# Quantised stage: how the normalised rows are transposed, and where values are evicted

## The diff under test

The turns on TensorE and both PSUM evictions behind them go. ScalarE normalises into one buffer and copies the upper bf16 part to `nat_h`; VectorE writes the lower part to `nat_l`; SyncE's queue transposes each by DMA into XTh and XTl, with the four loads of the LoRA "up" weights between the row tiles 4 to 7. The values and keys of batch 1 are evicted a few chunks earlier. The column sums of batch 1 stand behind quantised tile 3, not in front of tile 2. Later users of the same semaphores count eight more.

```diff
 (SyncE)
             sp.dma_start(LQW[:, :], lora_q).then_inc(lqw_in, 16)
-            load_weights(WT_AT["up"], 4)
+            def turn_rows(t):
+                for lo, part, made_part, landed in ((0, nat_h, nat_hi, hi_t[t]), (1, nat_l, nat_lo, lo_t[t])):
+                    sp.wait_ge(made_part, t + 1)
+                    sp.dma_start_transpose(out=per_tile((XTh, XTl)[lo])[:, :, t * P:(t + 1) * P], in_=part).then_inc(landed, 16)
+            for t in range(TT):
+                sp.wait_ge(xq_t[t], 16)
+            for t in range(TT):
+                turn_rows(t)
+                if t >= 4:
+                    load_weights(WT_AT["up"] + t - 4, 1)
             load_weights(WT_AT["org"], 8)
 (TensorE)
             def lora_query(b):
-                pe.wait_ge(t_lo, 2 * TB * (b + 1))
+                rows_in_place(1, range(b * TB, (b + 1) * TB))
...
             for t in range(2):
                 quantised_tile(t)
+            quantised_tile(2)
+            quantised_tile(3)
             pe.wait_ge(c_done, len(CHUNKS))
             column_sums(1)
-            quantised_tile(2)
-            pe.wait_ge(cb_done, 2)
-            turn_behind(0, 0)
-            quantised_tile(3)
-            turn_behind(1, 1)
             for t in range(4, TT - 1):
                 quantised_tile(t)
-                turn_behind(t - 2, t % 2)
             pe.wait_ge(cb_done, 4)
             pe.wait_ge(lqw_done, 1)
             lora_query(0)
             quantised_tile(TT - 1)
-            turn_behind(TT - 3, 1)
...
 (ScalarE)
-            chunks(26, 31)
+            chunks(26, 29)
             values_out(1)
-            chunks(31, 32)
+            chunks(29, 30)
             keys_out(1)
+            chunks(30, 32)
...
             def scale_rows(t):
                 root(TT + t, t % 2)
                 act.wait_ge(ln_bias, t + 1)
-                if t >= 2:
-                    act.wait_ge(turned, t - 1)
-                act.activation(xn[t % 2][:, :], X[:, t * D:(t + 1) * D], ACT.Identity, ...).then_inc(xn_done, 1)
+                if t > 0:
+                    act.wait_ge(nat_lo, t)
+                act.activation(xn[0][:, :], X[:, t * D:(t + 1) * D], ACT.Identity, ...).then_inc(xn_done, 1)
+                act.wait_ge(xn_done, TT + t + 1)
+                if t > 0:
+                    act.wait_ge(hi_t[t - 1], 16)
+                act.activation(nat_h, xn[0][:, :], ACT.Copy).then_inc(nat_hi, 1)
 (VectorE)
-            chunks(23, 31)
+            chunks(23, 27)
+            values_out(1)
+            chunks(27, 28)
+            keys_out(1)
             dve.wait_ge(rowq_done, TT)
             dve.tensor_scalar(rterm[:, :], ...).then_inc(rterm_done, 1)
-            values_out(1)
-            chunks(31, 32)
-            keys_out(1)
+            chunks(28, 30)
...
+            def lower_part(i):
+                t = i % TT
+                dve.wait_ge(nat_hi, i + 1)
+                if t > 0:
+                    dve.wait_ge(lo_t[t - 1], 16 * (i // TT + 1))
+                elif i == TT:
+                    dve.wait_ge(lo_t[TT - 1], 16)
+                dve.tensor_tensor(nat_l, xn[0][:, :], nat_h, ALU.subtract).then_inc(nat_lo, 1)

             def quantised_update(t):
...
-                statistics(TT + t, x_tile(t), t % 2, lambda: lo_parts(t - 2, t - 2) if t >= 2 else None)
+                statistics(TT + t, x_tile(t), t % 2)
+                if t > 0:
+                    lower_part(t - 1)
                 root_inverse(TT + t, t % 2)
...
             column_terms(0)
+            chunks(30, 32)
             quantised_update(0)
             quantised_update(1)
+            quantised_update(2)
             column_terms(1)
-            for t in range(TT):
-                dve.wait_ge(xq_t[t], 16)
-            quantised_update(2)
```

More of the change, by code:

```diff
@@ L267, in build @@
         lo_t = [sem(f"lo_t{t}") for t in range(TT)]
-        turned = sem("turned")
-        t_hi = sem("t_hi")
-        t_lo = sem("t_lo")
         lqw_hi = sem("lqw_hi")
@@ L492, in _ @@
                 if s == 0:
-                    sp.wait_ge(nat_lo, 2 * TT)
+                    sp.wait_ge(nat_lo, 3 * TT)
                     sp.wait_ge(abs_done, TT + 1)
@@ L713, in pair, with rows_in_place @@
                 return bank[2 * (m % 2)], bank[2 * (m % 2) + 1]
[L715 to L722, removed]
+            def rows_in_place(time, tiles):
+                for t in tiles:
+                    pe.wait_ge(hi_t[t], 16 * time)
+                    pe.wait_ge(lo_t[t], 16 * time)
             def quantised_tile(t):
@@ L793, in _ @@
             lora_spread(0)
-            turn_behind(TT - 2, 0)
             pe.wait_ge(cv_done, 2)
             lora_hidden(2)
-            turn_behind(TT - 1, 1)
             pe.wait_ge(h_lo, 1)
@@ L834, in token_tile @@
                 mm.then_inc(nat_mm, 1)
[L836 to L840, removed]
             def query_item(item, steps=()):
@@ L859, in first_queries @@
                 pe.wait_ge(wt_done, WT_AT["o"])
-                rows_in_place(1, range(TB))
+                rows_in_place(2, range(TB))
                 for item in range(Q_EARLY):
@@ L977, in _ @@
                 if item == Q_S:
-                    rows_in_place(1, range(TB, TT))
+                    rows_in_place(2, range(TB, TT))
                 if item == Q_TURN:
@@ L988, in gate_logits @@
             def gate_logits(b):
-                rows_in_place(2, range(b * TB, (b + 1) * TB))
+                rows_in_place(3, range(b * TB, (b + 1) * TB))
                 pe.wait_ge(rt_read, b)
@@ L1186, in rows_turned @@
                 if t > 0:
-                    act.wait_ge(hi_t[t - 1], 16 * (m // TT))
+                    act.wait_ge(hi_t[t - 1], 16 * (m // TT + 1))
                 elif m == 2 * TT:
                     act.wait_ge(o_lo, GROUPS)
+                else:
+                    act.wait_ge(hi_t[TT - 1], 16)
                 act.activation(nat_h, xn[0][:, :], ACT.Copy).then_inc(nat_hi, 1)
-                act.wait_ge(nat_hi, m - TT + 1)
+                act.wait_ge(nat_hi, m + 1)
                 act.dma_start_transpose(out=per_tile(XTh)[:, :, t * P:(t + 1) * P], in_=nat_h).then_inc(hi_t[t], 16)
@@ L1196, in rows_turned @@
                 before_lower()
-                act.wait_ge(nat_lo, m - TT + 1)
+                act.wait_ge(nat_lo, m + 1)
                 act.dma_start_transpose(out=per_tile(XTl)[:, :, t * P:(t + 1) * P], in_=nat_l).then_inc(lo_t[t], 16)
@@ L1203, in scale_rows @@
                 act.wait_ge(ln_bias, t + 1)
-                if t >= 2:
-                    act.wait_ge(turned, t - 1)
-                act.activation(xn[t % 2][:, :], X[:, t * D:(t + 1) * D], ACT.Identity, bias=lnv[t % 2][:, 6:7],
+                if t > 0:
+                    act.wait_ge(nat_lo, t)
+                act.activation(xn[0][:, :], X[:, t * D:(t + 1) * D], ACT.Identity, bias=lnv[t % 2][:, 6:7],
                                scale=lnv[t % 2][:, 5:6]).then_inc(xn_done, 1)
[L1209 to L1213, removed]
+                act.wait_ge(xn_done, TT + t + 1)
+                if t > 0:
+                    act.wait_ge(hi_t[t - 1], 16)
+                act.activation(nat_h, xn[0][:, :], ACT.Copy).then_inc(nat_hi, 1)
             def lora_exp(b):
@@ L1225, in hidden_out @@
                                scale=cvec[:, u:u + 1]).then_inc(h_hi, 1)
[L1227 to L1231, removed]
+            for t in range(TT):
                 scale_rows(t)
             lora_exp(0)
-            turned_out(TT - 2)
             hidden_out(0)
             hidden_out(1)
-            turned_out(TT - 1)
             hidden_out(2)
@@ L1565, in _ @@
             lora_shares(0)
-            lo_parts(TT - 2, TT - 2)
+            lower_part(TT - 1)
             hidden_lo(0)
             hidden_lo(1)
-            lo_parts(TT - 1, TT - 1)
             hidden_lo(2)
@@ L1590, in org_norm @@
                 if t == 0:
-                    dve.wait_ge(turned, TT)
+                    dve.wait_ge(nat_lo, TT)
                 else:
-                    dve.wait_ge(nat_lo, t)
+                    dve.wait_ge(nat_lo, TT + t)
                 dve.tensor_scalar(xn[0][:, :], x_tile(t)(None), mv[t % 2][:, 0:1], v[:, 5:6], ALU.subtract,
                                   ALU.mult).then_inc(xn_done, 1)
[L1596 to L1604, removed]
+                lower_part(TT + t)
             for t in range(TT):
@@ L1679, in output_norm @@
                 if t > 0:
-                    lower_part(TT + t - 1)
+                    lower_part(2 * TT + t - 1)
                 def free():
                     if t > 0:
-                        dve.wait_ge(nat_lo, TT + t)
+                        dve.wait_ge(nat_lo, 2 * TT + t)
                         dve.wait_ge(abs_done, t + 1)
@@ L1786, in _ @@
                 output_norm(t)
-            lower_part(2 * TT - 1)
+            lower_part(3 * TT - 1)
             absolute_sums(1)
```

## The program it belongs to

```python
def fake_quant(x, scale, zp):
    q = jnp.clip(jnp.round(x / s + z), QMIN, QMAX)
    return (q - z) * s

def _L0_xattn_ref(x1, x2, ...):
    return jnp.matmul(fake_quant(x1, ...), fake_quant(x2, ...))

def _L0_ffn_ref(x, W_org, lora_down, lora_up, lora_keys, Wq):
    base = jnp.einsum('bsi,oi->bso', x, W_org)
    q = jnp.einsum('bi,ki->bk', x.mean(axis=1), Wq)
    scores = jnp.einsum('bk,ek->be', q, lora_keys) / math.sqrt(K)
    coeffs = jax.nn.softmax(scores, axis=-1)
    h = jnp.einsum('bsi,eir->bser', x, lora_down)
    delta = jnp.einsum('be,bser,ero->bso', coeffs, h, lora_up)
    return base + delta * (SCALE * MULTIPLIER)

x = x + jnp.tanh(g_xattn[0]) * _L0_xattn_ref(_layernorm(x), ctx, ...)
x = x + jnp.tanh(g_ffn[0]) * _L0_ffn_ref(_layernorm(x), ...)
x = x + jnp.tanh(g_xattn[1]) * _L1_xattn_ref(_layernorm(x), ctx, ctx, ...)
x = x + jnp.tanh(g_ffn[1]) * _L1_ffn_ref(_layernorm(x), ...)
```

## Baseline

| | before |
|---|---|
| median of 3 runs | 1250.55 us (1250.3 to 1256.23) |
| profiled execution, its own time | 1254.74 us |
| span of its profile | 1252.9 us |
| TensorE (PE) matmul busy | 1223.0 us, 98% |
| VectorE (DVE) busy | 822.5 us, 66% |
| ScalarE (ACT) busy | 476.8 us, 38% |
| GpSimd (POOL) busy | 681.5 us, 54% |
| chain that ended last | PE 76%, DVE 16%, DMA 2%, issue 2%, POOL 2%, ACT 1% |
| mean granted TensorE clock | 0.991 |

### One profiled run, no edit

The page is one execution under the profiler, slowest core; times in us unless marked ns, Lnnn a source line. Parts: engine busy times, 40 slices in busy tenths (PEclk is TensorE's granted clock), DMA queues, the critical chain, the costliest instruction groups (busy, mean ns, idle before and its releaser), DMA issues.

```text
span 1252.9 us, 16926 instructions
## 1 busy us (share of the span) xinstructions
PE 1223.0 (98%) x6504; PEld 511.6 (41%) x6504; DVE 822.5 (66%) x1417; ACT 476.8 (38%) x826; POOL 681.5 (54%) x300
## 2 busy tenths in 40 slices
PE   8998899999999899999999999999989999999998
PEld 6664444444444232222222222234444444444443
DVE  7997833433356789989999899345528855737622
ACT  4675411000100467767777677743352010010000
POOL 6006997400043578888988898860263453624510
PEclk9998999999999999999999999999989999999999
DMA  9576243311532254545445454533493442523301
GB/s 353 170 250 168 85 130 106 68 34 35 115 110 76 60 120 106 116 92 108 108 102 117 91 117 87 101 69 59 133 213 97 138 121 100 183 84 101 117 16 51
DMA packets 86764, 141.20 MB, mean 113 GB/s; under 512 B 49056, under 2 KB 59296, under 8 KB 82592
## 3 DMA queue, kind: packets, MB, share of 16 engines
q1 hardware_dynamic: 45840, 94.03, 24.0%
q0 software_dynamic: 4608, 33.56, 13.3%
q10 hardware_dynamic: 36240, 12.60, 5.1%
HBM read 85.49 MB, written 10.49 MB: 77 GB/s over the span
## 4 chain that ended last, share of the span: by engine, by line
PE 76%; DVE 16%; DMA 2%; issue 2%; POOL 2%; ACT 1%; ACTq 0%; SPq 0%; POOLq 0%; DVEq 0%
PE bank L642 46%; PE bank L892 9%; DVE mxp L1625 8%; PE bank L879 6%; PE bank L961 5%; PE bank L924 5%; DVE xn L1615 2%; PE bank L678 2%; PE bank L668 1%; DVE R L1406 1%; DMA stage_c<-w_in 1%; DVE R L1359 1%; DMA R<-R 1%; POOL R L608 1%; POOL R L630 1%
## 5 line engine op out<-in xcount | busy, mean ns | idle before, releaser
L1625 DVE TENSOR_REDUCE mxp<-bank 128x1 f32<-128x512 f32 x512 | 320.2, 679 | 60.7 <-PE bank L879 60.4
L1275 ACT ACTIVATE R<-bank 128x512 f32<-128x512 f32 x512 | 273.9, 602 | 116.5 <-PE bank L961 113.3
L642 PE MATMUL bank<-XTh,R 128*128 128x512 bf16 x896 | 280.7, 383 | 4.6 <-POOL R L630 4.4
L608 POOL TENSOR_TENSOR R<-R 128x2048 f32<-128x2048 f32 x48 | 218.6, 4555 | 35.5 <-ACT R L1275 29.4
L642 PE MATMUL bank<-R 128*128 128x512 bf16 x960 | 209.2, 379 | 0.0
L642 PE MATMUL bank<-XTl,R 128*128 128x512 bf16 x448 | 171.5, 383 | 0.0
L630 POOL TENSOR_TENSOR R<-stage_pair,R 128x1024 bf16<-128x1024 f32 x32 | 75.4, 2371 | 140.4 <-DVE R L1779 85.8
L642 PEld LDWEIGHTS bank<-R 128*128 128x128 bf16 x960 | 93.7, 98 | 113.5
L879 PE MATMUL bank<-R 96*128 96x512 bf16 x352 | 134.8, 383 | 4.6 <-DVE mxp L1625 3.0
L892 PE MATMUL bank<-R,stage_c 128*32 128x512 f32 x1024 | 137.3, 608 | 0.5 <-ACT R L1275 0.5
L961 PE MATMUL bank<-R 98*128 98x512 bf16 x352 | 134.5, 382 | 2.0 <-ACT R L1275 2.0
(11 more groups left out here) (194 smaller groups left out, 1489.0 us busy)
## 6 DMA issues: line engine op xcount, KB each, us to landing
stage_pair<-wts_in SPq DMA_DIRECT2D x35, 512.0 KB, 3.6
R<-R POOLq DMA_DIRECT2D x16, 1024.0 KB, 7.0
stage_pair<-R POOLq DMA_DIRECT2D x16, 1024.0 KB, 7.0
stage_pair<-w_in SPq DMA_DIRECT2D x32, 512.0 KB, 3.6
stage_c<-w_in SPq DMA_DIRECT2D x32, 512.0 KB, 3.7
R<-q_scr SPq DMA_DIRECT2D x48, 128.0 KB, 2.5
XTh<-ctx_t_in SPq DMA_DIRECT2D x11, 512.0 KB, 7.4
XTh<-ctx_nat_in SPq DMA_DIRECT2D x9, 512.0 KB, 3.6
```

Source lines behind the costliest of these rows:

```text
L608: pool.tensor_tensor(PS[(0, 1, 2, 1)[j]], PB[2 * j % 4], PB[2 * j % 4 + 1], ALU.add).then_inc(p_add, 1)
L642: mm = pe.matmul(o, a, m, start=first and a is ah and bs is bh, stop=last and a is al)
L1275: act.activation(PB[kt % 4][:, h * S:(h + 1) * S], bank[t_bank(g, t)][:, :], ACT.Exp, scale=float(HD) ** -0.5).then_inc(exp_done, 1)
L1625: dve.tensor_reduce(mxp[head // REP % 2][:, m, n // 2, n % 2:n % 2 + 1], bank[s_bank(u)][:, :], AX.X, ALU.max).then_inc(s_max, 1)
```

## Forecast, written ahead of the run

The prediction took TensorE to wait for VectorE in this stage. Gains of 4 us (first LoRA query) and 2.7 (turns of tiles 5 to 7), less 1 (LoRA shares), gave 5.7 us: 1244.8 us, range 1240 to 1250.

## On the chip

The edit cost 0.76% of the run time.

The changed kernel took 1262.87 us (median, 1257.76 to 1263.39), the kernel before, run beside it, 1250.42 us: a ratio of 1.0076, 95% interval 1.0041 to 1.011 (the two medians alone give 1.0100, inside it). It is slower by under 1%; in a second measurement the ratio was 1.0067 (1.0046 to 1.0089).

The account below looks back on a forecast made before the run.

Parts of the forecast that it names:

- Earlier start, 3.5 us at the first update of X: Start of the stage: evicting the values between chunks ends TensorE's 5.03 us wait, so VectorE's first update comes 3.5 us earlier.
- The pace stays near 5.7 us: VectorE's updates of quantised tiles: a row-wise subtraction of about the same size replaces the 1.27 us split, keeping the pace.
- First LoRA query near 135.3 us, bound by row tile 3: TensorE's first LoRA query, at 139.30 before, waits only for row tile 3's transposed lower part: 4 us gained.
- 2.7 us from the turns of the last three tiles, less 1 us for the LoRA shares: Tiles 5 to 7, where TensorE is the bound: turns of 0.9 us each saved, about 1 us given back waiting.
- Carried to the end because TensorE is saturated: Behind the stage: the summed gain of 5.7 us reaches the kernel's end, as TensorE is saturated there.
- The named way to a slower kernel: SyncE's queue: a tile's transposes, 3.4 us each, run serially, row tiles every 8 us, clock falls: 1258 us; chance slower 0.08.

## Afterwards

### Why the prediction was wrong

The main cause of the slower time is the place of the new row transposes in SyncE's queue: they stand behind weight loads that wait for GpSimd. The first was issued at 121.41 us with its data ready at 116.0, took 5.0 us to land behind the loads still under way, and VectorE stood still for 5.2 us. With only the queue reordered (two of the four loads behind the first two row tiles) the kernel took 1258.28 us (1.0054 of before, against 1.0076 for the change), and the first LoRA query came 5.2 us earlier. In three pairs of kernels that differ in the queue alone, the reordered one took 0.4 to 0.9% less (1.0044 against 1.0094, 1.0035 against 1.0075, 0.9988 against 1.0077). The second cause is that the new row-wise operations of VectorE are slowed beside GpSimd. With these taken away and the queue left, the time stayed at 1260.28 us (1.0077, interval 1.0056 to 1.0099). Only with both out of the way did the kernel come to 1249.13 us, 0.9988 of before (interval 0.9972 to 1.0003): level with it, not shown to be faster. That kernel leaves the lower bf16 part of the stage out (zeros are written).

- **Earlier start, 3.5 us at the first update of X.** This step failed too. The wait of 5.03 us for the values did go. But the first update began at 108.98 us, 1.5 later than the 107.45 before. Three of the chunk operations moved behind the column terms ran beside GpSimd and took 2.74, 2.84 and 2.71 us instead of 0.69: 6.2 us more. With these chunks put first, the update began at 105.5, 2.0 earlier than before the change.
- **"The pace stays near 5.7 us" from one update to the next.** This step failed. The replaced split read PSUM and an SBUF tile and took 1.27 us with GpSimd busy; the new subtraction has both inputs in SBUF and takes 1.23 us alone but 1.54 to 3.05 beside GpSimd. The prediction took it as "of about the same size". The first six took 13.1 us in all (1.64, 1.23, 2.81, 1.54, 2.82, 3.05), 5.7 more than six at 1.23.
- **First LoRA query near 135.3 us, bound by row tile 3.** This step failed most visibly: the query came at 146.66, and what ended its wait was GpSimd's split of the query weights. The estimate took the 3.4 us of a transpose from issue to landing and took the issue for immediate. The late transpose of row tile 0 held the third update, that held the column terms of batch 1 (129.78 instead of 116.53; 5.2 us of it the wait, most of the rest their new place behind that update), and GpSimd idled for 11.0 us until 131.26. Reordering the queue alone brought the query to 141.50; with both obstacles away it came at 135.59, near the forecast, though there too GpSimd's split ended its wait.
- **2.7 us from the turns of the last three tiles, less 1 us for the LoRA shares.** Not reached: TensorE waited 2.98 us for the first LoRA mean, which stood behind the seventh update on VectorE. That mean began at 157.60 instead of 146.33, 11.3 us later. The terms: 1.5 of later start, 5.2 for row tile 0, 5.7 of slowed lower parts, 1.2 for one lower part more ahead of it, less 1.6 of waits for ScalarE's square root (1.95 to 0.33 us). They add up to 12.0, 0.7 more than was measured; that 0.7 is not explained.
- **Carried to the end because TensorE is saturated.** The carrying was right in kind. The first LoRA scores were 9.5 us late; TensorE's lowered clock behind them added 1.7 (0.66 granted at 160 to 163 us), a wait for the shares 0.4, and the turns of the last two tiles gave 1.7 back, so that the first update of a token tile came 9.9 us later (224.19 against 214.27). The last output update was 11.9 later (918.21 against 906.34). Of the 2 us more, 1.8 stand in one operation just ahead of it, VectorE's TENSOR_SCALAR that writes the normalised rows: 2.60 us beside GpSimd, 0.81 before the change.

```profile
915.69 2.60 DVE L1674 TENSOR_SCALAR xn<-X,mv,lnv 128x1024 f32<-128x1024 f32 x1
```

- **The named way to a slower kernel.** It had the slower side, SyncE's queue and the clock, but another mechanism: the two transposes of a row tile one after the other, a tile every 8 us. The two landed in 3.1 to 3.2 us each (medians), were issued 1.3 to 4.8 us apart as their data became ready, and the tiles came every 4.7 to 8.2 us; not they but the loads ahead of the first of them were in the way. Its price was 1258 us, 5 under the measured time.

Removing TensorE's turns can gain time in this stage. In the kernel with both obstacles away, the token tiles began 4.2 us earlier than before the change (210.08 against 214.27), where 5.7 were forecast; 2.1 of these come from the earlier first update (105.39 against 107.45). The change turned 7.5 us of TensorE's work, much of it in the shadow of VectorE, into a path through ScalarE, VectorE and SyncE's queue, each step of which stood behind something slow.

### What to carry to other kernels

A DMA that moves onto the path must be costed from when its queue is free, not from when its data is ready: list what stands ahead of it in the issuing engine's program, and what each of those waits for. When a VectorE operation with PSUM input is replaced by one whose inputs are all in SBUF, size it beside what GpSimd does at that time, not from an idle stretch. Where two obstacles lie one behind the other, taking one away can show little: from 1.0075 of the time before, the faster lower part alone left 1.0077, the reordered queue alone 1.0035, and both together 0.9988. A repair without effect doesn't clear its cause.

### What the runs showed of the hardware

- VectorE's fp32 TENSOR_SCALAR from SBUF to SBUF, 128x1024, took 0.69 us, and 2.71 to 2.84 us while GpSimd ran TENSOR_TENSOR on SBUF (2.3 us each). Its TENSOR_TENSOR with two SBUF inputs, 128x1024, took 1.23 us, and 1.54 to 3.05 beside GpSimd, shortest where it met only the end of a GpSimd instruction. Operations with one input in PSUM kept their 1.40 us for two halves beside GpSimd. GpSimd loses as well: its four additions to X took 9.29 us beside operations with an input in PSUM, and 10.26 to 10.95 beside the others.
- The Trainium skill, "SBUF — State Buffer", section "SBUF: two separate sides", gives the reason: VectorE and GpSimd share one port pair under an exclusive lock, held for a whole instruction, and VectorE needs it in a 2-port perf mode or, against a GpSimd instruction that reads SBUF, with two SBUF inputs. The runs agree: what a chunk operation lost, 2.0 to 2.2 us, is not more than one GpSimd addition (2.3 us), and the PSUM form of the lower part lost nothing.
- The order of the starts went with the duration: VectorE's TENSOR_SCALAR ahead of the last output update took 0.81 us where it began at 905.47 and GpSimd's next instruction at 905.60, and 2.60 us where GpSimd's began at 915.62 and it at 915.69. Both rows are of one execution each, and GpSimd's spans are rough.
- A transpose of 128x1024 bf16 issued by SyncE took 3.0 to 3.2 us from issue to landing with no load under way, and of the six issued within 5 us behind a weight load in the changed kernel five took 3.9 to 5.8 us.
